# A metaformer block (attention, then a routed MLP): the order of the vector steps, the scatters and the projection rounds within a pass is changed

## The edit

The tables of units are new. The transposes of x start a unit earlier, so that mean and variance of the next image come at unit 9 instead of 10. The routing's gate stage is cut in two: the ranks at unit 10 and the gates at 13, instead of both at 9; the stages behind it move by one to three units. The eight scatters are issued one at a time at units 19 to 30, instead of two in each of units 18 to 21, and count on two semaphores, four tiles each, so that the jobs `c` of tiles 0 to 3 wait only for the first four. The rounds lie 4.5 units apart instead of 5 (the last starts at 55 instead of 59), and the jobs `a`, `b`, `c` lie 1.91 units apart from unit 19 to 63, instead of 2 apart from 16 to 62. In the last two images the routing and the jobs `a`, `b`, `c` have tables of their own, also changed.

```diff
--- before.py
+++ after.py
@@ -227,14 +227,16 @@
     return out
 
 
-X_UNITS = tuple(range(2, NT + 2))
-ROUNDS = tuple(range(14, 64, 5))
-POST_UNITS = tuple(range(16, 64, 2))
-LATE_POST_UNITS = tuple(range(20, 44))
-
-EARLY_ROUTE = {"stats": 1, "rstd": 2, "logits": 5, "exp": 6, "gates": 9, "classes": 12, "pairs": 14, "place": 16, "put": 18}
-LATE_ROUTE = {"stats": 45, "rstd": 46, "logits": 48, "exp": 49, "gates": 50, "classes": 52, "pairs": 53, "place": 58, "put": 60}
-TABLE_AT, GX_AT = 59, 63
+X_UNITS = tuple(range(1, NT + 1))
+ROUNDS = tuple(14 + (9 * r + 1) // 2 for r in range(NT + 2))
+POST_UNITS = tuple(19 + 44 * i // (3 * NT - 1) for i in range(3 * NT))
+LATE_POST_UNITS = tuple(22 + i // 2 for i in range(3 * NT))
+
+EARLY_ROUTE = {"stats": 1, "rstd": 2, "logits": 5, "exp": 6, "ranks": 10, "gates": 13, "classes": 15, "pairs": 17,
+               "place": 18, "put": (19, 21, 22, 23, 25, 26, 27, 30)}
+LATE_ROUTE = {"stats": 35, "rstd": 36, "logits": 38, "exp": 39, "ranks": 40, "gates": 41, "classes": 42, "pairs": 43,
+              "place": 46, "put": (47, 48, 49, 50, 51, 52, 53, 54)}
+TABLE_AT, GX_AT = 48, 63
 
 
 def unit_jobs(post_units):
@@ -425,7 +427,7 @@
     s_filled = sem("s_filled")
     s_wg = sem("s_wg")
     s_wgc = sem("s_wgc")
-    s_scatter = sem("s_scatter")
+    s_scatter = [sem("s_scatter_low"), sem("s_scatter_high")]
     s_carry = sem("s_carry")
     s_wload = sem("s_wload")
     s_bload = sem("s_bload")
@@ -503,7 +505,9 @@
             pool.wait_ge(s_filled, 16 * NPAIR)
             fill.now(pool.tensor_copy(rows_id, iota_i[:, :]))
 
-            pool.dma_start(mlp.y_tokens[B * NTOK:B * NTOK + P, :], rows[:, 0, 0:C]).then_inc(s_scatter, 16 * NT)
+            for i in range(2):
+                spare = B * NTOK + i * P
+                pool.dma_start(mlp.y_tokens[spare:spare + P, :], rows[:, 0, 0:C]).then_inc(s_scatter[i], 8 * NT)
 
         @block.tensor
         def _(pe):
@@ -859,13 +863,14 @@
             route.now(dve.tensor_tensor(spot[:, :, :], spot[:, :, :], by_pair(member), ALU.mult))
             dve.tensor_reduce(index_f[:, :], spot[:, :, :], AX.X, ALU.add).then_inc(s_job_done, 1)
             dve.wait_ge(s_job_done, done + 1)
-            dve.wait_ge(s_scatter, 16 * NT * routes(img)[-1 if t else 0][1])
+            for half in s_scatter:
+                dve.wait_ge(half, 8 * NT * routes(img)[-1 if t else 0][1])
             dve.tensor_copy(index[:, :], index_f[:, :]).then_inc(s_index, 1)
         elif kind == "z":
             tile_table(dve, bank, route)
         else:
-            if t == 0:
-                dve.wait_ge(s_scatter, 16 * NT * img)
+            if t % (NT // 2) == 0:
+                dve.wait_ge(s_scatter[2 * t // NT], 8 * NT * img)
                 if not has_pre(img):
                     dve.wait_ge(s_res, NT // 2 * img)
             scale = 1.0 / (WSCALE * OSCALE)
@@ -891,7 +896,7 @@
         route.now(dve.tensor_reduce(top[:, :], logits[:, :, :], AX.X, ALU.max))
         dve.tensor_tensor(logits[:, :, :], logits[:, :, :], bc(top[:, :]), ALU.subtract).then_inc(s_logit, 1)
 
-    def row_gates(dve, number, route):
+    def row_ranks(dve, number, route):
 
         dve.wait_ge(s_exp, number)
         p_i = expo[:, :, :].unsqueeze(3).to_broadcast([P, NT, NE, NE])
@@ -905,6 +910,9 @@
         route.now(dve.tensor_reduce(rank[:, :, :], beats[:, :, :, :], AX.X, ALU.add))
         route.mark(dve.tensor_scalar(unmask[:, :, :], rank[:, :, :], 2.0, None, ALU.is_ge))
         route.now(dve.tensor_scalar(rank[:, :, :], rank[:, :, :], 2.0, None, ALU.is_lt))
+
+    def row_gates(dve, number, route):
+
         route.now(dve.tensor_tensor(gates[:, :, :], expo[:, :, :], rank[:, :, :], ALU.mult))
         route.now(dve.tensor_reduce(part[:, :], gates[:, :, :], AX.X, ALU.add))
         route.now(dve.scalar_tensor_tensor(part[:, :], total[:, :], 1e-9, part[:, :], ALU.mult, ALU.add))
@@ -1020,14 +1028,14 @@
                 if u == at["rstd"]:
                     pool.wait_ge(s_var2, number)
                     pool.tensor_tensor(rows_rstd, var2[:, :], minus_half[:, 0:NT], ALU.pow).then_inc(s_rstd2, 1)
-                if u == at["put"]:
+                if u == at["put"][0]:
                     pool.wait_ge(s_rows, number)
                     pool.wait_ge(s_index, number)
                     pool.tensor_tensor(scatter_ok[:, :], var2[:, 0:1], var2[:, 0:1], ALU.add)
-                if 0 <= u - at["put"] < NT // 2:
-                    for t in range(2 * (u - at["put"]), 2 * (u - at["put"]) + 2):
-                        pool.indirect_dma_start(mlp.rows[:, :], bass.IndirectOffsetOnAxis(ap=index[:, t:t + 1], axis=0),
-                                                rows[:, t, :], None).then_inc(s_scatter, 16)
+                if u in at["put"]:
+                    t = at["put"].index(u)
+                    pool.indirect_dma_start(mlp.rows[:, :], bass.IndirectOffsetOnAxis(ap=index[:, t:t + 1], axis=0),
+                                            rows[:, t, :], None).then_inc(s_scatter[2 * t // NT], 16)
             if has_pre(img) and has_post(img):
                 for i in range(NT // 2 - 1):
                     if ("c", 2 * i + 1) in jobs_at(img, u - 1 if u else 0):
@@ -1077,7 +1085,7 @@
                     dve.wait_ge(s_job, jobs_before(B - 1))
                 mlp.split_piece(dve, u // WUNIT - 1, u % WUNIT)
             for at, number in routes(img):
-                for stage, step in (("stats", row_stats), ("logits", row_logits), ("gates", row_gates),
+                for stage, step in (("stats", row_stats), ("logits", row_logits), ("ranks", row_ranks), ("gates", row_gates),
                                     ("classes", row_classes), ("pairs", row_pairs)):
                     if u == at[stage]:
                         step(dve, number, route)
@@ -1092,7 +1100,7 @@
                 if u == X_UNITS[-1] + 1:
                     wait_taken(dve, img, ("x", NT - 1))
                     mean_and_var(dve, pre, stats, mean[:, :], var[:, :], tmp8[:, :], LN1_EPS, s_var)
-                if u == ROUNDS[0] - 2:
+                if u == ROUNDS[0] - 3:
                     for t in range(2):
                         split_rows(dve, img, t, pre)
                 r = sum(first <= u for first in ROUNDS) - 1
@@ -1101,7 +1109,7 @@
                     head_norms(dve, img, r, pre)
                 if v in (0, 2, 3) and 0 < r <= NT:
                     split_heads(dve, img, r - 1, pre, (0, 2, 3).index(v))
-                if v == 4 and 0 <= r and r + 2 < NT:
+                if v == 3 and 0 <= r and r + 2 < NT:
                     split_rows(dve, img, r + 2, pre)
         if has_post(img):
             assert post.n == POST_STEPS, post.n
@@ -1159,7 +1167,8 @@
                     pool_image(pool, i * 2 + 3 + k, 1 - k)
             pool_image(pool, B - 1, 1)
             pool_image(pool, B, 0)
-            pool.wait_ge(s_scatter, 16 * NT * (B + 1))
+            for half in s_scatter:
+                pool.wait_ge(half, 8 * NT * (B + 1))
 
         @block.vector
         def _(dve):
```

## What the kernel has to compute

```python
# x: [16, 192, 32, 32]
x = x + attention(ln_c(x))       # 8 heads of 24; q and k normalised; softmax(q k^T * temperature) v; projection
t = to_tokens(x)                 # [16, 1024, 192]
n = ln_t(t)
probs  = softmax(n @ gate_w + gate_b)                 # 4 experts
masked = probs * top2_mask
masked = masked / (masked.sum(-1) + 1e-9)
h = gelu(n @ w1[e] + b1[e])      # 768 wide, exact gelu
y = h @ w2[e] + b2[e]
t = t + sum_e masked[e] * y[e]
x = from_tokens(t)
```

## The kernel as it stood

| | |
|---|---|
| time, median of 3 runs | 2823.03 us (2817.43 to 2830.2) |
| profiled execution, own time | 2849.2 us |
| its span | 2846.6 us |
| PE busy | 2505.1 us (88%) |
| ACT busy | 1786.6 us (63%) |
| DVE busy | 1710.0 us (60%) |
| POOL busy | 1406.2 us (49%) |

### Its profile

The page is one execution under the profiler, slowest core; times in us unless marked ns, Lnnn a source line. Parts: engine busy times, 40 slices in busy tenths (PEclk is TensorE's granted clock), DMA queues, the critical chain, the costliest instruction groups (busy, mean ns, idle before and its releaser), DMA issues. The chain is left out here.

```text
span 2846.6 us, 58847 instructions
## 1 busy us (share of the span) xinstructions
PE 2505.1 (88%) x18693; PEld 1321.8 (46%) x18693; DVE 1710.0 (60%) x4886; ACT 1786.6 (63%) x2228; POOL 1406.2 (49%) x1136
## 2 busy tenths in 40 slices
PE   4699889889889888888888887599999999999975
PEld 2334333333333333333333322377777777777754
DVE  6557666666666666666666656555555555555522
ACT  2487677667667667667677675355556555655542
POOL 2334435435425434434434432477777777777750
PEclk9799999999999999999999999799999999999997
DMA  3211111111111111111111133444444444444419
GB/s 87 56 50 41 46 45 47 45 46 51 41 46 50 43 48 51 39 49 51 40 49 52 39 114 129 177 150 172 162 160 168 151 175 156 167 161 159 175 62 334
DMA packets 160274, 276.40 MB, mean 97 GB/s; under 512 B 21552, under 2 KB 129552, under 8 KB 150576
## 3 DMA queue, kind: packets, MB, share of 16 engines
q1 hardware_dynamic: 141648, 245.37, 26.8%
q0 software_dynamic: 13344, 27.87, 2.7%
q10 hardware_dynamic: 5056, 0.42, 0.3%
HBM read 174.07 MB, written 49.59 MB: 79 GB/s over the span
## 5 line engine op out<-in xcount | busy, mean ns | idle before, releaser
L784 ACT ACTIVATE probs<-ps_s 128x1024 f32<-128x1024 f32 x1024 | 1013.6, 1022 | 335.7 <-PE ps_s L683 329.5
L1351 POOL TENSOR_TENSOR h_split<-h_f,h_split 128x512 f16<-128x512 f32 x444 | 552.3, 1244 | 237.1 <-ACT h_f L1328 230.1
L696 PE MATMUL ps_o<-probs,v_aug 128*32 128x512 f32 x4096 | 573.6, 634 | 0.6 <-ACT probs L784 0.6
L1046 POOL TENSOR_TENSOR inv_norm<-sumsq,minus_half 128x16 f32<-128x16 f32 x128 | 375.2, 2932 | 401.1 <-DVE sumsq L989 400.8
L1278 PE MATMUL ps_h<-m_xn_t,packs 128*128 128x512 f16 x2220 | 552.6, 380 | 0.5 <-DVE m_xn_t L1413 0.5
L1324 ACT ACTIVATE h_split<-ps_h,packs 128x512 f16<-128x512 f32 x444 | 305.1, 687 | 391.5 <-PE ps_h L1278 391.5
L1292 PE MATMUL ps_y<-packs,h_split 128*128 128x192 f16 x5328 | 511.9, 245 | 0.8 <-POOL h_split L1351 0.8
L1292 PEld LDWEIGHTS ps_y<-packs,h_split 128*128 128x128 f16 x5328 | 452.9, 97 | 105.8 <-POOL h_split L1351 2.2
L683 PE MATMUL ps_s<-stacks_odd 98*128 98x512 f16 x1024 | 320.0, 399 | 27.1 <-DMA stacks_odd<-heads 23.3
L683 PE MATMUL ps_s<-even 98*128 98x512 f16 x1024 | 318.9, 397 | 22.8 <-DMA even<-heads 18.7
L1328 ACT ACTIVATE h_f<-ps_h,packs 128x512 f32<-128x512 f32 x444 | 301.7, 679 | 0.0
(11 more groups left out here) (213 smaller groups left out, 2883.0 us busy)
## 6 DMA issues: line engine op xcount, KB each, us to landing
packs<-expert_pack SPq DMA_DIRECT2D x74, 1635.0 KB, 6.9
even<-heads SPq DMA_DIRECT2D x192, 96.0 KB, 2.4
stacks_odd<-heads SPq DMA_DIRECT2D x192, 96.0 KB, 2.4
tile_rows<-sorted_rows SPq DMA_DIRECT2D x37, 400.0 KB, 6.6
tokens<-in_x_dram SPq DMA_DIRECT2D x17, 768.0 KB, 5.5
y_in<-y_tokens SPq DMA_DIRECT2D x16, 768.0 KB, 8.9
out_dram<-y_out SPq DMA_DIRECT2D x16, 768.0 KB, 7.1
even<-heads SPq DMA_DIRECT2D x128, 48.0 KB
```

The lines of the kernel that those rows point to most:

```text
L696: mm = pe.matmul(ps_o[32 * j:32 * j + 32, f, :], v_aug[:, par, m, g * GH + j, :], probs[:, (GH * p + j) % PRING, f * HALF:(f + 1) * HALF], ...
L784: act.activation(probs[:, u % PRING, :], ps_s[:, u % 2, :, :].rearrange("p f n -> p (f n)"), ACT.Exp).then_inc(s_probs, 1)
L1046: pool.tensor_tensor(inv_norm[:, t, :], sumsq[:, t, :], minus_half[:, :], ALU.pow).then_inc(s_inv, 1)
L1351: pool.tensor_tensor(h_split[:, n % HSPLIT, 1, :], h_f32[:, n % HBUF, :], h_split[:, n % HSPLIT, 0, :], ALU.subtract).then_inc(s_h, 1)
```

## On the chip

New time over old: 0.9684, so faster.

The changed kernel takes 2741.43 us (2738.52 to 2745.79) against 2826.61 us (2817.43 to 2832.23) for the kernel before (medians of four runs each): a ratio of 0.9684, 95% interval 0.9663 to 0.9706, so 3.2% faster.

The account below looks back on a forecast made before the run. TensorE was taken to set the pace. Waits of 8.5 us plus 4.0 us of clock made 12.5 us a pass; half given back left about 6.5, over 14 passes 90 us: 2733 us, range 2675 to 2800.

Parts of the forecast that it names:

- 3.6 us a pass for the split of the rows: TensorE's wait for the first xn_split, behind mean and variance after thirteen gate steps: 3.6 us a pass gone.
- 3.4 us a pass as gone at the start of a pass: TensorE's wait at the next pass's first scores for the last head copies: 3.4 us gone by starting head transposes earlier.
- half of VectorE's 3.0 us wait for the scatters: x1 on VectorE waits up to 3.0 us for the scatters; half counted as gone, tile 0 awaiting only the first four.
- waited for inv_norm on GpSimd: VectorE's scaling waits up to 2.4 us for inv_norm, which the eight bunched scatters delay on GpSimd.
- 4.0 us a pass for the clock: Clock lost in the two slow 12 us stretches, 12 x 0.14 and 12 x 0.19, regained: 4.0 us a pass.
- its two stretches: 12 us at the xn_split wait and at the pass end: TensorE busy 8.01 and 8.63 us, clock 0.86 and 0.81.
- 6 us a pass back to the closer rounds: Half the gain given back: rounds 10% closer, VectorE busy 10.5 of 12 us, TensorE stopping at late evictions.
- 12.5: Gain per pass before the give-back: 8.5 us of waits plus 4.0 us of clock.
- the 6.5 that it kept: Net gain after giving half back: about 6.5 us a pass, over 14 passes.
- the total of 90 us: Whole forecast gain: about 6.5 us a pass over 14 passes.
- The forecast's rival: VectorE and GpSimd fall behind; new waits of 14 us a pass replace 12.5; about 2845 us; slower had chance 0.06.

## Afterwards

### Why the prediction was right, and where its terms were off

The kernel became 85.2 us faster, 3.2%. The main cause is the new order of VectorE's steps early in a pass: mean and variance of the next image ahead of the routing's ranks and gates. With the old order alone put back the changed kernel took 2805.74 us, some 63 us more; the new order made alone in the kernel before took some 54 us off. What it removes is one wait of TensorE in every pass, for the first split of the normalised rows: 43.7 us in twelve passes before, none after, 43.6 us with the old order back.

How the wait came about can be read at the instructions. With the old order back, in one pass, VectorE and TensorE's first matmul on the split:

```profile
707.75 0.19 DVE L920 TENSOR_TENSOR gates<-gates,part 128x32 f32<-128x32 f32 x1
708.06 0.17 DVE L113 TENSOR_TENSOR mean<-stats 128x8 f32<-128x8 f32 x1
...
710.90 0.38 DVE L985 TENSOR_SCALAR xn<-tokens,mean,rstd 128x192 f32<-128x192 f32 x1 [1.75 <-POOL rstd L1045]
...
712.02 0.50 PE L731 MATMUL ps_m<-ident,xn_split 128*128 128x128 f16 x3 [3.64 <-DVE xn_split L988]
```

In the changed kernel, VectorE, and TensorE's first matmul on the split:

```profile
684.74 0.17 DVE L113 TENSOR_TENSOR mean<-stats 128x8 f32<-128x8 f32 x1
...
685.67 0.17 DVE L120 TENSOR_TENSOR var<-var,tmp 128x8 f32<-128x8 f32 x1
685.76 0.18 DVE L904 TENSOR_REDUCE total<-expo 128x8 f32<-128x32 f32 x1
...
687.75 0.38 DVE L985 TENSOR_SCALAR xn<-tokens,mean,rstd 128x192 f32<-128x192 f32 x1
...
689.43 0.34 PE L731 MATMUL ps_m<-ident,xn_split 128*128 128x128 f16 x3
```

With the old order the mean starts after the last gate step, and then VectorE stands idle for 1.75 us until GpSimd has made rstd. (In the kernel before, steps of the next routing stage stood in part of this hole, and the idle time was 0.94 us.) In the new order the ranks run in that hole: from 685.76 to 687.75 VectorE has hardly a pause, GpSimd ends rstd at 687.66, and TensorE reaches its matmul without a wait. The order gains twice, once by what no longer stands ahead of the mean and once by what fills the wait for GpSimd. The start of x and of the first split one unit earlier is part of this order in both runs and was not separated from it.

Point by point:

- The forecast counted 3.6 us a pass for the split of the rows. Measured: 3.64 us (43.7 us in twelve passes), all of it gone. Right.
- It counted 3.4 us a pass as gone at the start of a pass, where the first scores wait for the head copies. Mis-sized: the waits there fell from 30.7 to 12.6 us in twelve passes, 1.5 us a pass, and with the rounds and the output jobs put back they were 30.0 us. The 3.4 us had been read at one pass start. The starts differ by turns: on the even buffer the waits were 2.0 us at most and are gone; on the odd one they were up to 3.6 us, and at five of six starts 2.3 to 3.0 us stay. These five fall on the turns of the loop over pairs of passes, so the copies of the heads were not the whole of that wait (last section).
- It counted half of VectorE's 3.0 us wait for the scatters, as the first projection would wait for four of them and no longer for eight. This step failed. In the pass read before, no wait of TensorE is put down to that one; TensorE stopped for an eviction that came late because the scaling ahead of it waited for inv_norm on GpSimd, which the forecast had named and not counted:

```profile
755.52 0.17 DVE L997 SCALAR_TENSOR_TENSOR scale<-inv_norm,temps 128x16 f32<-128x16 f32 x1 [2.41 <-POOL inv_norm L1046]
757.22 0.34 PE L727 MATMUL ps_m<-ident,xn_split 128*128 128x128 f16 x3 [2.32 <-DVE heads L835]
761.26 0.16 DVE L872 SCALAR_TENSOR_TENSOR dots<-ps_m,gx_res 128x4 f32<-128x4 f32 x1 [2.99 <-DMA sorted_rows<-rows,index]
```

VectorE's wait for the scatters did go, from 20.6 us in twelve passes to none, but not by the wait for four: with the scatters bunched and a wait for all eight it stayed away, and with the rounds and the output jobs put back and a wait for only four it was 34.0 us. At unit 28, where the change puts the first projection, VectorE did not wait for the scatters, bunched or spread; at its old place, 26, it did. What the spread of the scatters is worth was seen with them bunched again: the kernel took some 23 us more, VectorE waited 42.9 us instead of 27.1 for GpSimd's norms, and TensorE 36.3 instead of 20.4 us at the output transposes. TensorE's wait at the row transposes fell from 35.3 to 4.0 us; the new order alone cut it to 22.8, and no single part put back brought it above 8.0, so the rest belongs to no one part.
- It counted 4.0 us a pass for the clock. TensorE's busy time for the same 7800 matmuls fell by 34.2 us, 2.85 us a pass; the granted clock at the split of the rows went from 0.86 to 1.00. Somewhat too much: the forecast took the shortfall of the clock over whole stretches, in which TensorE also stood still, and standing still is not made longer by a slow clock. Over the busy time alone its two stretches give 8.01 x 0.14 + 8.63 x 0.19 = 2.8 us (an estimate). That this meets the measured 2.85 is partly luck, as a third slow stretch of that pass was left out (its busy time is short of 12 us by the 2.32 us wait above), and at most turns of the loop the low clock stays.

```profile
752.00:764.00 12.00, 9.68 (x64) 3.59 (x62) 6.05 (x19) 6.62 (x8) 9.41 (x7) 0.86 0.09 30
```

- It gave 6 us a pass back to the closer rounds (half of 12.5 is 6.25; the 6.5 that it kept is rounded up). Too much: the new waits are some 3.2 us a pass, 36.0 us in twelve passes at the output transposes where there were 12.4, 9.0 us at the transposes of x, and 5.7 us of the scores for ScalarE where there were none. VectorE did not saturate: busy 9.36 of 12 us in the middle of a pass, against 9.50 before, and 10.13 at 696 to 708 us, where it was fuller.

Summed, the trace shows 7.9 us a pass over the twelve passes where the forecast had 6.5 over fourteen. Since the profiled execution of before was longer than its timed ones, 107.5 us between the two traces stand against 85.2 us between the medians; scaled by that, 7.9 is about 6.3 us (an estimate). So the total of 90 us came out near 85 partly by luck, as errors of both signs met: the wait at the start of a pass and the clock were put too high, the scatters' part too low and on the wrong wait, and the price of the closer rounds too high.

The forecast's rival, in which VectorE and GpSimd fall behind in closer rounds and eat up all of the gain, did not come about: with the rounds put back to 5 units and the output jobs to their old places the kernel was some 31 us slower, not faster. What each of these two is worth was not separated.

What stays open: the three parts (order of steps, rounds with output jobs, scatters), each undone by itself, cost 63, 31 and 23 us, together more than the whole; which shared wait belongs to which part is not settled.

### What to carry to other kernels

Where one engine sends a small result to another and waits for its answer, put independent steps of its list into that wait, and put the producer of what the bottleneck needs next ahead of steps whose results are due later: here the old order, with thirteen short steps ahead of the mean, cost about 2% of the kernel. A wait that returns in every pass should be summed over all passes before it is priced; one pass here showed 3.4 us where the mean was 2.6. A wait of another engine counts only where the bottleneck stops for it: VectorE's 3.0 us for the scatters stopped TensorE nowhere in the pass shown, its 2.4 us for the norms did. When the bottleneck's stops are removed, count the clock it gets back over its busy time, not over the whole stretch.

### What the runs showed of the hardware

The wait at the start of a pass that stayed is on every second pass, where the loop over pairs of passes turns. TensorE after the change, at the start where the loop is entered, at one inside the loop body, and at a turn:

```profile
379.82 1.03 PE L687 MATMUL ps_s<-stacks_odd 98*128 98x512 f16 x4
```

```profile
672.32 0.60 PE L707 MATMUL ps_m<-w_all,o_t 128*128 128x196 f16 x5
672.76 0.60 PE L687 MATMUL ps_s<-even 98*128 98x512 f16 x2
```

```profile
769.50 0.59 PE L707 MATMUL ps_m<-w_all,o_t 128*128 128x196 f16 x5
772.74 0.85 PE L687 MATMUL ps_s<-stacks_odd 98*128 98x512 f16 x2 [2.64 <-DMA stacks_odd<-heads]
```

The loop body runs six times, so the loop turns back five times, and the trace has five such stops, one at each turn (2.27 to 2.97 us). The start where the loop is entered uses the same odd buffer and has none. The profile names the head copies at four of the five, but they were issued the same time ahead of the two starts at 672.76 and 772.74 us. The DMA queues around the turn (764 to 775 us):

```profile
q8 instruction: 2, 0.03, 1.5%
q14 instruction: 4, 0.03, 1.0%
```

At each of the five turns these two queues carried 6 packets in such a window. At the starts inside the loop body they carried none at four of six, around 672.76 us too, and 1 and 3 at the other two, without a stop. So the likely cause is the loading of instructions at the turn of the loop, 2.3 to 3.0 us on every second pass, which earlier copies can't remove. The Trainium skill says, in "Runtime: NRT & Kernel Launch", section "Instruction fetch mechanics", that a taken branch to a target outside the loaded window makes the engine fetch it before it goes on; the trace is in keeping with it, with a stop and 6 packets at every turn. No kernel without the loop was run, so this is argued from the trace.

After four of these five stops the granted clock falls: 0.86 in the 12 us from the stop, as from 769.5 us; after the fifth, a stop of 2.27 us up to 1363.89 us, it stays at 1.00, as it does where TensorE is hardly interrupted. The two levels are 1.2 and 2.4 GHz. The Trainium skill, "TensorE: Matmul & The Clock Gate", section "Part 1: The HAM clock gate", says that "the default state is throttled, and activity releases the throttle"; the trace agrees where the clock falls after a stop and is back at 1.00 from 780 us on. The runs put a price on it: with the old order of steps put back, and with it the wait for the row split, TensorE's busy time for the same 7800 matmuls was 1101.1 us instead of 1083.7, so each of the twelve waits of 3.6 us cost on average another 1.45 us in clock.
